# Local-attention scores on eight array tiles, from a q without zero padding

### Which function is being tuned?

```python
DIM, DEPTH, HEADS, DIM_HEAD, WINDOW = 128, 6, 16, 64, 32
def local_attention(q, k, v):                 # windows of 32 queries
    bq = q.reshape(b, h, nw, w, d)
    bk2, bv2 = look(bk), look(bv)             # each window and the one before: 64 keys
    sim = jnp.einsum('bhwie,bhwje->bhwij', bq, bk2) * QK_SCALE
    sim = jnp.where(mask, -jnp.finfo(sim.dtype).max, sim)
    return jnp.einsum('bhwij,bhwje->bhwie', jax.nn.softmax(sim, -1), bv2)
def attn_layer(x, Wqkv, qs, ksc, Wo):
    q, k, v = split(x @ Wqkv); q, k = rotary(l2norm(q)*qs), rotary(l2norm(k)*ksc)
    return local_attention(q, k, v) @ Wo
for i in range(DEPTH):
    x = attn_layer(shift_tokens(x), ...) + x
    x = ffn_layer(shift_tokens(x), ...) + x
```

### What was edited?

- q is copied as it is into `qT` by one operation of ScalarE for a half (four pairs); the zeros are gone.
- The scores of a tile are one operation for both halves. Each head is multiplied alone: 64 rows (the head's), 32 stationary columns (one window's queries), 64 moving columns. The first head of every pair goes to one PSUM bank, the second to another; a bank's 128 partitions are two windows x two pairs x 32 queries.
- The mask is added by a matmul of 64 rows for each bank.
- P times V is one operation for both halves; P is laid out by head parity, not by half.
- The orders of all engines in both blocks, the PSUM banks, and the number of stages (5 to 6) are new.

```diff
-        qz = sb("qz", [P, PAIRS, 4, 2, WINDOW])
+        qT = sb("qT", [P, PAIRS, TILE])
-        pT = sb("pT", [P, PAIRS, 2, 2, 2, WINDOW])
+        pT = sb("pT", [P, PPH, 2, 2, 2, 2, WINDOW])
-        STAGES = 5
+        STAGES = 6
...
-            def scores(b, h):
+            def scores(b):
                 if not b.first:
                     pe.wait_ge(halo_done, b.n - b.L + 1)
-                done(pe, qz_done[h], b)
-                done(pe, kt_done[h], b)
-                bank = take_bank(pe, b.bank.s[h], (sub_done[h], b.n + 2))
+                for h in range(HALVES):
+                    done(pe, qt_done[h], b)
+                    done(pe, kt_done[h], b)
+                out = [take_bank(pe, b.bank.s[i], (sub_done[i], b.n + 2)) for i in range(2)]
                 which = 0 if b.first else 1 if b.t % 2 else 1 + b.t // 2
-                nc.tensor.matmul(bank[:, :].rearrange("p (j k) -> p j k", k=P), identb[:, :],
-                                 maskb[:, which, :].unsqueeze(1).broadcast_to([P, PPH, P]),
-                                 start=True, stop=False, skip_group_check=True)
-                for j in range(PPH):
-                    for w in range(4):
-                        u, wl = divmod(w, 2)
-                        pr = h * PPH + j
-                        last = nc.tensor.matmul(
-                            bank[64 * wl:64 * wl + 64, j * P + u * 64:j * P + u * 64 + 64],
-                            qz[:, pr, w, :, :].rearrange("p a q -> p (a q)"),
-                            kT[:, pr, WINDOW * w:WINDOW * w + 64],
-                            start=False, stop=(j == PPH - 1 and w == 3), skip_group_check=True)
-                last.then_inc(s_done[h], 1)
+                for i in range(2):
+                    rows = slice(DH * i, DH * (i + 1))
+                    nc.tensor.matmul(out[i][:, :].rearrange("p (j k) -> p j k", k=P), spreadb[rows, :],
+                                     maskb[rows, which, :].unsqueeze(1).broadcast_to([DH, PPH, P]),
+                                     start=True, stop=False, skip_group_check=True)
+                for j, u, wl, s, i in itertools.product(range(PPH), range(2), range(2), range(2), range(2)):
+                    rows, pr, w = slice(DH * i, DH * (i + 1)), 2 * j + s, 2 * u + wl
+                    place = WINDOW * (2 * wl + s)
+                    last = nc.tensor.matmul(
+                        out[i][place:place + WINDOW, j * P + u * 64:j * P + u * 64 + 64],
+                        qT[rows, pr, WINDOW * w:WINDOW * (w + 1)], kT[rows, pr, WINDOW * w:WINDOW * w + 64],
+                        start=False, stop=(j == PPH - 1 and u == 1), skip_group_check=True)
+                last.then_inc(s_done, 1)
...
-            def p_times_v(d, h):
+            def p_times_v(d):
...
             def place_q(b, h):
                 done(act, tq_done[h], b)
-                before(act, s_done[h], b)
-                for i in range(2):
-                    last = nc.scalar.activation(
-                        qz[64 * i:64 * i + 64, h * PPH:(h + 1) * PPH, :, i, :],
-                        banks[b.bank.q[h]][64 * i:64 * i + 64, :].rearrange("p (j w q) -> p j w q", w=4, q=WINDOW),
-                        ACT.Copy)
-                last.then_inc(qz_done[h], 1)
+                before(act, s_done, b)
+                nc.scalar.activation(qT[:, h * PPH:(h + 1) * PPH, :],
+                                     banks[b.bank.q[h]][:, :].rearrange("p (j t) -> p j t", t=TILE),
+                                     ACT.Copy).then_inc(qt_done[h], 1)
```

The new order of TensorE for a step of the first block, whole:

```diff
             def full_step(at):
-                run(at[1], project_qk, 1)
+                run(at[1], project_qk, 2)
+                run(at[2], transpose_k, 1)
+                run(at[4], mean)
+                run(at[3], project_v, 1)
+                run(at[2], transpose_k, 0)
+                run(at[3], project_v, 0)
+                run(at[2], transpose_q, 1)
+                run(at[4], variance)
                 run(at[3], transpose_p, 1)
-                run(at[1], project_qk, 3)
-                run(at[1], project_qk, 2)
-                run(at[2], transpose_k, 0)
                 run(at[3], transpose_p, 0)
-                run(at[2], scores, 1)
-                run(at[3], p_times_v, 1)
+                run(at[2], scores)
                 run(at[4], spread)
-                run(at[2], scores, 0)
-                run(at[3], p_times_v, 0)
+                run(at[0], project_qk, 0)
+                run(at[0], project_qk, 1)
                 run(at[4], ffn_gate)
+                run(at[3], p_times_v)
+                run(at[0], project_qk, 3)
                 run(at[4], ffn_up)
-                run(at[2], project_v, 1)
                 run(at[3], project_out)
-                run(at[1], transpose_q, 1)
+                run(at[4], ffn_down)
                 run(at[1], transpose_q, 0)
-                run(at[4], ffn_down)
-                run(at[2], project_v, 0)
-                run(at[3], mean)
-                run(at[1], transpose_k, 1)
-                run(at[0], project_qk, 0)
-                run(at[3], variance)
```

More of the change, by code:

```diff
@@ L14 @@
+import itertools
 from collections import namedtuple
@@ L164, in bass_macaron @@
             [sem(f"{s}{i}") for i in range(2)] for s in ("v_done", "tq_done", "tk_done"))
-        s_done, tp_done, pv_done = (
-            [sem(f"{s}{i}") for i in range(2)] for s in ("s_done", "tp_done", "pv_done"))
+        tp_done = [sem(f"tp_done{i}") for i in range(2)]
+        s_done, pv_done = (sem(s) for s in ("s_done", "pv_done"))
         qk_done, = (
@@ L172, in bass_macaron @@
             sem(s) for s in ("gate_done", "up_done", "down_done"))
-        qz_done, kt_done, exp_done = (
-            [sem(f"{s}{i}") for i in range(2)] for s in ("qz_done", "kt_done", "exp_done"))
+        qt_done, kt_done, exp_done = (
+            [sem(f"{s}{i}") for i in range(2)] for s in ("qt_done", "kt_done", "exp_done"))
         vt_done, pt_done = (
@@ L379, in transpose_p @@
                 transpose(bank, pb[:, h, :]).then_inc(tp_done[h], 1)
-            def p_times_v(d, h):
-                done(pe, pt_done[h], d)
-                done(pe, vt_done[h], d)
-                pe.wait_ge(v_moved[h], (d.n + 1) * 16)
+            def p_times_v(d):
+                for h in range(HALVES):
+                    done(pe, pt_done[h], d)
+                    done(pe, vt_done[h], d)
+                    pe.wait_ge(v_moved[h], (d.n + 1) * 16)
                 if not d.first:
                     pe.wait_ge(v_carried, (d.n - d.L) * 16)
-                if h == 1:
-                    for wl in range(2):
-                        take_bank(pe, d.bank.o[wl], (ot_done, d.n + 2))
+                for wl in range(2):
+                    take_bank(pe, d.bank.o[wl], (ot_done, d.n + 2))
                 pe.sem_inc(pe_held, 1)
-                for j in range(PPH):
-                    for wl in range(2):
-                        src = vt if wl else vs
-                        for i in range(2):
[L395 to L401, removed]
+                for j, s, wl, i in itertools.product(range(PPH), range(2), range(2), range(2)):
+                    src, pr = vt if wl else vs, 2 * j + s
+                    first_col = pr % PPH * P + i * DH
+                    last = nc.tensor.matmul(
+                        banks[d.bank.o[wl]][64 * i:64 * i + 64, pr * 64:(pr + 1) * 64],
+                        src[:, pr // PPH, first_col:first_col + DH],
+                        pT[:, j, wl, s, i, :, :].rearrange("p u q -> p (u q)"),
+                        start=True, stop=True, skip_group_check=True)
+                last.then_inc(pv_done, 1)
             def project_out(d):
@@ L568, in layer_step @@
                 run(at[2][2], ffn_down)
+                run(at[1][0], scores)
+                run(at[2][3], mean)
+                run(at[1][2], project_qk, 0)
+                run(at[2][3], variance)
+                run(at[1][0], project_v, 0)
+                run(at[1][2], project_qk, 1)
+                run(at[1][0], project_v, 1)
+                run(at[2][3], spread)
+                run(at[1][2], project_qk, 2)
                 run(at[2][3], ffn_gate)
-                run(at[1][0], scores, 1)
@@ L579, in layer_step @@
                 run(at[1][1], transpose_q, 1)
-                run(at[1][1], scores, 0)
-                run(at[1][1], transpose_k, 1)
-                run(at[2][3], ffn_down)
+                run(at[1][1], project_v, 1)
+                run(at[1][1], project_v, 0)
                 run(at[1][0], transpose_p, 1)
+                run(at[1][1], scores)
+                run(at[1][3], project_qk, 1)
+                run(at[1][0], p_times_v)
+                run(at[1][3], project_qk, 0)
+                run(at[1][3], project_qk, 2)
@@ new lines, in layer_step @@
+                run(at[1][3], project_qk, 3)
+                run(at[1][2], transpose_k, 0)
+                run(at[1][0], project_out)
+                run(at[1][2], transpose_q, 1)
```

(241 more changed lines are left out.)

425 lines of the change are left out of this document (118 added, 307 removed).

### Where does the old version spend its time?

One profiled execution on the slowest core, in us unless ns is written; L12 is line 12 of the kernel. 1 busy time (PEld: TensorE's weight loads), 2 busy tenths in 40 slices (PEclk: granted clock), 3 DMA queues, 4 the chain that ended last, 5 costly groups with the idle time before them and its releaser, 6 DMA issues. The chain is left out here.

```text
span 2339.8 us, 73849 instructions; the slowest of 8 cores (2327.1 to 2339.8 us)
## 1 busy us (share of the span) xinstructions
PE 2103.6 (90%) x25237; PEld 1787.2 (76%) x25237; DVE 1832.2 (78%) x4309; ACT 1826.3 (78%) x3435; POOL 1735.0 (74%) x2188
## 2 busy tenths in 40 slices
PE   5899999999999999999999999999988778778987
PEld 4787888888888888888888888887874557666776
DVE  5788988888888888888888888888952458567775
ACT  2788888888888888888888889888862358667675
POOL 4788788888788788888788888788740168667765
PEclk8999999999999999999999999999996889889999
DMA  5112112121111212111111211112110010211111
GB/s 148 33 38 67 39 38 60 36 67 43 38 54 42 63 40 59 39 53 53 40 54 40 63 40 45 52 38 67 34 38 14 0 44 20 70 55 55 54 45 28
DMA packets 68865, 111.58 MB, mean 48 GB/s; under 512 B 9898, under 2 KB 39218, under 8 KB 66835
## 3 DMA queue, kind: packets, MB, share of 16 engines
q1 hardware_dynamic: 68500, 106.86, 16.0%
HBM read 46.93 MB, written 0.13 MB: 20 GB/s over the span
## 5 line engine op out<-in xcount | busy, mean ns | idle before, releaser
L1156 POOL TENSOR_TENSOR qk<-raw,scratch 128x512 f32<-128x512 f32 x468 | 597.1, 1277 | 129.4 <-DVE scratch L880 126.4
L1195 POOL TENSOR_TENSOR qk<-qk,inv 128x512 f32<-128x512 f32 x468 | 489.0, 1056 | 39.1 <-POOL qk L1156 20.8
L329 PE MATMUL bank<-w_hi,x_hi 128*128 128x512 f32 x702 | 330.6, 471 | 89.3 <-issue 52.7
L603 ACT ACTIVATE scratch<-bank 128x512 f32<-128x512 f32 x468 | 278.7, 598 | 133.3 <-PE bank L331 118.9
L870 DVE TENSOR_TENSOR raw<-bank,tab 128x512 f32<-128x512 f32 x468 | 318.6, 681 | 49.5 <-POOL tab L1142 27.5
L880 DVE TENSOR_TENSOR scratch<-bank,tab 128x256 f32<-128x256 f32 x936 | 347.5, 413 | 1.1 <-POOL tab L1142 1.0
L889 DVE TENSOR_REDUCE sums<-scratch 128x8 f32<-128x512 f32 x468 | 308.2, 678 | 30.7 <-ACT scratch L603 18.6
L341 PE MATMUL bank<-identf,qk 128*128 128x128 f32 x1872 | 280.3, 280 | 45.4 <-POOL qk L1195 34.8
L396 PE MATMUL bank<-pT,v_area 128*64 128x64 f32 x7488 | 271.5, 227 | 39.8 <-issue 39.1
L369 PEld LDWEIGHTS bank<-kT,qz 128*64 128x64 f32 x7488 | 237.2, 138 | 72.4 <-issue 72.4
L1201 POOL TENSOR_TENSOR scratch<-scratch,rinv 128x512 f32<-128x512 f32 x234 | 243.9, 1045 | 63.5 <-DVE rinv L911 63.5
(11 more groups left out here) (121 smaller groups left out, 3915.6 us busy)
## 6 DMA issues: line engine op xcount, KB each, us to landing
v_area<-v_area SPq DMA_DIRECT2D x234, 192.0 KB, 2.4
wraw<-w_qkv_dram SPq DMA_DIRECT2D x12, 1536.0 KB, 8.8
v_area<-v_area SPq DMA_DIRECT2D x105, 128.0 KB, 2.3
trig_sb<-trig_dram SPq DMA_DIRECT2D x96, 128.0 KB, 2.4
wo<-w_o_dram SPq DMA_DIRECT2D x12, 512.0 KB, 4.5
w<-w_dram SPq DMA_DIRECT2D x12, 341.0 KB
w<-w_dram SPq DMA_DIRECT2D x12, 128.0 KB
xm<-x_t_dram SPq DMA_DIRECT2D x1, 1024.0 KB, 6.2
```

Source lines behind the costliest of these rows:

```text
L329: nc.tensor.matmul(out[:, :], hi, w_part(w_hi, a.L, k), start=True, stop=False)
L1156: nc.gpsimd.tensor_tensor(qk[:, i, :], cosp[:, i, :], sinp[:, i, :], ALU.add).then_inc(rope_done[i], 1)
L1195: nc.gpsimd.tensor_tensor(heads(qk[:, i, :]), heads(qk[:, i, :]), per_head(rnorm[:, i, :]), ALU.mult).then_inc(norm_done[i], 1)
```

### How long did it take before?

| | |
|---|---|
| time, median of 3 | 2341.44 us (2339.84 to 2345.99) |
| profiled execution | 2341.88 us, span 2339.8 us on the slowest core |
| spans of the 8 cores | 2327.1 to 2339.8 us |
| TensorE matmul busy | 2103.6 us, 90% |
| VectorE, ScalarE, GpSimd busy | 78%, 78%, 74% |
| granted TensorE clock, mean of the slowest core | 0.967 |

### Did it help?

Change in run time: -6.0%.

| | before | after |
|---|---|---|
| time | 2341 us | 2200 us (2199.60 and 2200.80) |
| ratio after to before | | 0.9395, 95% interval 0.9376 to 0.9413 |
| profiled execution, its span | 2341.88 us, 2339.8 us | 2200.8 us, 2199.0 us |
| busy: TensorE, VectorE, ScalarE, GpSimd | 90, 78, 78, 74% | 91, 83, 76, 79% |

The change is 6% faster, 141 us. Two of the four runs of the kernel after lie in the chip's slower state (2343 and 2372 us) and are left out of the ratio, so the plain median, 2271.85 us, says nothing.

What follows compares the result with a forecast made beforehand. The prediction took TensorE, with a small hole in every step, to bound the first block. Its sum was 2341 - 50 (hole) + 5 (sixth stage) - 6 (last block) = 2290 us, 8 in 10 between 2190 and 2410.

Steps and rivals of the forecast that it cites:

- ScalarE's relief: Copies of q, first block: one operation of about 0.6 us replaces two of 589 ns, 1.2 us less a step.
- No gain on TensorE by itself, and about half a microsecond from the hole: First block: new scores 2.6 us against 2.68; about half a microsecond of idle time won, 50 us over 96 steps.
- the hole: TensorE's 1.03 us idle before the projection in each 17.95 us step of the first block, where the gain was expected.
- the cheaper scores: Scores of a tile: 128 smaller records plus masks, 2.2 + 0.4 = 2.6 us, against 2.68 us before.
- The last block: The last block's 21 tiles were to give a few us more, entered in the sum as 6 us.
- 5 us for the sixth stage: Pipeline ends: the added sixth stage costs one step's rest, about 5 us.
- The old scores: Scores of a step before the change: two masks of 0.31 us and two runs of 1.03 us, 2.68 us.
- the break-even: New scores cost as much as the old ones when one record takes 16 to 18.5 ns.
- A record at 17 ns, so TensorE gains nothing by itself: Score matmuls: neighbours in different row and column tiles overlap more, near 17 ns a record, 2.6 us of scores.
- The masks: Mask added to a tile's new scores: 0.31 to 0.62 us.
- The strongest way to slower: 32 ns for a record whatever its size: Scores grow 1.7 us a tile, 200 us over 117 tiles, holes return about half: 2440 us; slower by over 0.3%: 0.32.

### Why the direction was right and the size wrong

The forecast was 2290 us, 51 less than before, by ScalarE's relief in the new orders. Measured were 2200 us, 141 less: almost three times the gain, inside the range of 2190 to 2410 but at its fast end.

**The main cause of the gain** is the saved work and the new orders together, and neither alone:

| | old work on TensorE and ScalarE | less work on both |
|---|---|---|
| old orders | 2341 us | ratio 0.9998: nothing |
| new orders | ratio 0.9950: 12 us | ratio 0.9395: 141 us |

The "less work" of the upper row is a kernel before with one copy of q for a half and half of the score products left out, 0.85 us of TensorE a tile; that of the lower row is the change itself, 0.89 us. The "old work" of the lower row is the kernel after with q copied in two operations and the masks done five times, about 0.87 us a tile. "New orders" stands for all the rest of the change: the orders of all engines, the banks, the sixth stage, P times V in one operation. No run took these apart.

**"No gain on TensorE by itself, and about half a microsecond from the hole": the step that failed.** The forecast put the cheaper scores at nothing (2.6 us against 2.68) and took the gain from TensorE's idle time of 1.03 us in a step, the hole, of which 1.2 us less of ScalarE would win about half, 50 us. In fact the scores took 1.74 us, 0.89 less, and the mean step of the first block fell by 1.06 us, from 17.99 to 16.93. TensorE's busy share was 94.9% and became 96.2% (200 to 1400 us), so by its account 0.8 us of the 1.06 are less work and 0.3 less idle time.

What either relief is worth was measured by putting it back in the new orders. With two copies of q the kernel took 2272 us against 2201, so ScalarE's relief is worth 71 us, and TensorE then waits 0.96 us for q in the step looked at: the copy stands right before the scores and these right before VectorE's row maximum. With the masks done four times, 0.65 us of TensorE a tile, it took 2221 us: 21 us. With two copies and the masks done five times, 0.87 us a tile, it took 2331.5 us: 131 us, of which TensorE's part, on top of the doubled copies, is 59. So the forecast was right that ScalarE's relief counts in the new orders, and priced it too low; it was wrong that TensorE gains nothing.

The hole could not give the price. In the old orders ScalarE's relief alone brought nothing (ratio 0.9994), nor did it together with 0.85 us less of TensorE a tile (0.9998). TensorE stood there for GpSimd's `x_lo` (the low part of a tile of x); GpSimd had waited 1.10 us for VectorE's cosine and sine products, and VectorE 0.29 us for GpSimd's next table and for ScalarE's squares of TensorE's projection. That ring is 17.95 us long, with neither the copies of q nor the scores on it. Who waited for whom told what a saving was worth; the size of the hole did not.

**The sum.** The first block went from 1727.1 to 1625.7 us over 96 steps: 101 us instead of 50. The last block gained 34 us where 6 were forecast: it was priced by its 21 tiles alone, and its order was new as well. The forecast's 5 us for the sixth stage was not measured apart. The old scores were 2.63 us and not 2.68, as the second of the two runs took 0.98 us; that moves the break-even by less than half a nanosecond a record.

**"A record at 17 ns, so TensorE gains nothing by itself": wrong by a third.** A record took 11.1 ns and the scores of a tile 1.74 us, not 2.6. The order over eight tiles makes it: neighbours with other rows and other columns overlap. With only four tiles in turn it took 16.1 ns, with runs of eight matmuls in one tile 46.2 ns, and the kernel 2610 us. Both of these also wrote their neighbours into one PSUM bank, where the change alternates between two; the share of that was not measured. The Trainium skill, "TensorE: Matmul & The Clock Gate", "Part 3: Packing small matmuls — row/col tiling", says that matmuls in different tiles of the array run at the same time, which these runs bear out. The same page, in "Wait — 56ns, not 53.3ns?", gives about 25 ns as the least distance from one matmul to the next however small it is; here the distance was 11.1 ns over 128 records in a row, each with its own weight load, and the measurement decides. The masks, which the forecast put at 0.31 to 0.62 us, took 0.32 us: two matmuls of 64 rows on different rows ran in the time of one.

**"The strongest way to slower: 32 ns for a record whatever its size."** It did not come. Even with four tiles in turn a record took 16.1 ns, half of that.

**What of the gain is lost again.** TensorE now runs 32725 matmul records where it ran 25237, and as many weight loads, and in the scores it runs them three times as fast; that seems to have a price that the forecast did not see. The timeline of TensorE after, one disturbed step:

```profile
1013.50 1.48 PE L375 MATMUL bank<-kT,qT 64*32 64x64 f32 x128
1016.90 0.32 PE L438 MATMUL bank<-identf,ln_inv 128*128 128x128 f32 x1 [1.91 <-issue]
...
1020.23 2.65 PE L399 MATMUL bank<-pT,v_area 128*64 128x64 f32 x64
```

TensorE stands for 1.91 us behind the scores though nothing that the profile shows is missing. The granted clock from 1016.9 to 1022.8 us is 0.71, and P times V takes 2.58 us to the next operation at 1022.81 instead of 2.01. Between 150 and 1640 us there are 25 gaps of over 1 us between starts of matmuls; 23 of them have a packet of the instruction queue (q8) that begins from 1.6 us ahead of the gap to its end, and they make 42 us. Nearly all, 22 of the 25, begin in a run of scores or within one operation behind it. Of the 90 runs of scores in that stretch 36 have no packet that begins from 1.6 us ahead of them to their end, and none of those took over 1.44 us; of the 54 that have one, the slowest tenth took about 3.5 us or more.

The number of the records is not enough for it. The kernel with runs of eight matmuls in one tile has the same 32725 records and the same 269 packets of that queue, but feeds them at 46.2 ns and not 11.1, and has no gap over 1 us between 150 and 1640 us. The scores on the page of the kernel after, and then of that one (count, busy us, mean ns, idle time before):

```profile
L375 PE MATMUL bank<-kT,qT 64*32 64x64 f32 x14976 | 179.6, 227 | 37.0 <-issue 37.0
```

```profile
L375 PE MATMUL bank<-kT,qT 64*32 64x64 f32 x14976 | 709.3, 219 | 0.0
```

So the stops come with the pace of the records and a packet together. That instructions arrive too late for TensorE there fits all of this, but no run changed their supply alone, so it stays open.

**Also open:** which ring holds the new step. The new step's engines are busy for 86 to 96% (400 to 1400 us), and both added loads, on TensorE and on ScalarE, lengthened it; it was not followed round.

### What carries over to other kernels?

Where several engines work in fixed orders, follow the waits around one step before pricing a saving: work that was not on the ring was worth nothing (0.85 us of TensorE and 1.2 us of ScalarE a tile brought 0.0% here), and much the same work was worth 131 us once the orders were rebuilt. So a saving and a new order are to be judged together, not as a sum. For small matmuls, rotate through all tiles of the array in program order; the order of the loop alone was worth a factor of four for a record here.

### What did the runs show of the hardware?

- The distance between fp32 records of 64 moving columns: 32 ns with 64 stationary columns in two column tiles, 16.1 ns with 64 rows x 32 columns in four tiles in turn, 11.1 ns in eight (and two PSUM banks in turn), 46.2 ns in runs of eight matmuls in one tile.
- Two bf16 matmuls of 64 rows and 512 columns on different rows, into different banks: 0.32 us together. Each further pair behind it cost 0.22 us (eight in 0.97 us).
- With 128 records at 11.1 ns in a row, TensorE stopped for 1.1 to 3.3 us now and then, 23 times in 1490 us together with packets of the instruction queue, nearly always in such a run or just behind it. The same 128 records at 46.2 ns were not stopped once, and the 32-record runs of the kernel before took 1.12 us at most.
